# A four-layer graph kernel: bank clearing, first scores, ScalarE work at a layer boundary and adjacency loads put in another order

## The edit

The two bank memsets and two small ones move from layer 0's VectorE program to the very start of VectorE's work. In layer 0's prologue the first scores are issued ahead of the second set of row tiles and of the hidden product of block 2, and the engines around follow that order. At the end of layer 1 ScalarE's pieces for layer 2 (two halves of a normalization, the copy out of the bank, the table load) move to earlier places. In layer 2 each adjacency load is issued three steps ahead instead of two, with the same semaphore waits.

```diff
@@ multi, ScalarE prologue
         evac_rows(0, 0, 0)
+        evac_rows(0, 1, 0)
         copy_we(2, 0, 2)
-        evac_rows(0, 1, 0)
@@ multi
+    def clear():
+        nc.vector.memset(O[:, :], 0.0)
+        nc.vector.memset(WE[:, :], 0.0)
+        nc.vector.memset(shares[:, 0:1], -0.8)
+        nc.vector.memset(shares[:, 1:2], -0.2).then_inc(s["set"], 1)
+    block.clear = clear
@@ multi, VectorE prologue
-        nc.vector.memset(shares[:, 0:1], -0.8)
-        nc.vector.memset(shares[:, 1:2], -0.2)
-        nc.vector.memset(O[:, :], 0.0)
-        nc.vector.memset(WE[:, :], 0.0).then_inc(s["set"], 1)
...
         weights(0, 0, 0, 0)
+        weights(0, 1, 0, 0)
         top_lanes(2, 2)
-        weights(0, 1, 0, 0)
@@ multi, TensorE prologue
         tiles(0, 0, 0)
+        scores(0, 0, 0)
+        tiles(0, 1, 0)
         hidden(2, 0, 2, 0, True)
-        tiles(0, 1, 0)
-        scores(0, 0, 0)
         scores(0, 1, 0)
@@ single, ScalarE step
                 elu(t - 1, (slot - 1) % R8)
+            if known(t) and t == T - 1:
+                later.normalize_half(2, 2)
...
                 column_exp(t + 2, (slot + 2) % R8)
+            if known(t) and t == T - 2:
+                const.sizes(act)
+                later.evac_xt(0, 0)
+                nc.scalar.preload_act_table_set("exp_and_others")
             divide(t, slot)
...
             if known(t) and t == T - 3:
                 const.lengths(act)
                 later.normalize_half(0, 0)
-            if known(t) and t == T - 2:
-                const.sizes(act)
-                later.evac_xt(0, 0)
                 later.normalize_half(1, 1)
-                nc.scalar.preload_act_table_set("exp_and_others")
             if known(t) and t == T - 1:
                 later.evac_xt(1, 1)
                 later.tanh(0, 0)
-                later.normalize_half(2, 2)
@@ relational, GpSimd
-            if not known(t) or t + 2 < T:
-                load_adj(t + 2, (slot + 2) % R8)
+            if not known(t) or t + 3 < T:
+                load_adj(t + 3, (slot + 3) % R8)
             if known(t) and t == 0:
                 before.power(pool, 1)
...
             load_adj(0, 0)
             load_adj(1, 1)
+            load_adj(2, 2)
             layer1.tail()
@@ layers, VectorE
+            l0.clear()
             const.dve(dve)
             l0.dve(dve)
```

## What the kernel has to compute

```python
def _L0(h, adj, W, a):          # 8 heads
    Wh = (h @ W).reshape(b, n, 8, 16).transpose(0, 2, 1, 3)
    e = einsum(Wh, a[:16])[..., :, None] + einsum(Wh, a[16:])[..., None, :]
    e = where(adj == 0, -inf, e); e = where(e >= 0, e, 0.2 * e)
    return softmax(e) @ Wh      # heads joined

def _L1(h, adj, W, a):          # 1 head
    Wh = h @ W.T
    e = leaky_relu((Wh @ a1)[:, :, None] + (Wh @ a2)[:, None, :], 0.2)
    return elu(softmax(where(adj == 0, -9e15, e)) @ Wh)

def _L2(x, adj, ...):           # adj holds 0 and 1, so one relation is left
    h = x @ W_loop.T; g = h @ Wg_loop.T
    return relu(adj_t @ ((h + b_loop) * sigmoid(g + bg_loop)))

def _L3(x, adj, ...):           # 4-head attention, output projection
    ...

x = _layernorm(x + _L0(x, adj)); x = _layernorm(x + _L1(x, adj))
x = _layernorm(x + _L2(x, adj)); x = _layernorm(x + _L3(x, adj))
```

## The kernel as it stood

| what | value |
|---|---|
| median of 3 executions (744.63 to 745.73) | 744.84 us |
| the profiled execution's own time / its span in the trace | 746.21 / 742.2 us |
| PE (TensorE) busy | 687.0 us, 93% of the span |
| VectorE (DVE), ScalarE (ACT), GpSimd (POOL) busy | 83%, 75%, 56% |
| the chain of waits, shares of the span: PE, DVE, issue, ACT | 82%, 8%, 5%, 3% |
| PE busy in 364 to 376 us (boundary of layers 1 and 2), granted clock there | 6.01 of 12 us, 0.72 |
| PE busy in 376 to 388 us, granted clock there | 11.34 of 12 us, 0.86 |
| PE busy in 400 to 412 us (inside layer 2), granted clock there | 12.00 of 12 us, 1.00 |

### One profiled run, no edit

One profiled execution on the slowest core, in us unless ns is written; L12 is line 12 of the kernel. 1 busy time (PEld: TensorE's weight loads), 2 busy tenths in 40 slices (PEclk: granted clock), 3 DMA queues, 4 the chain that ended last, 5 costly groups with the idle time before them and its releaser, 6 DMA issues.

```text
span 742.2 us, 26151 instructions
## 1 busy us (share of the span) xinstructions
PE 687.0 (93%) x8452; PEld 514.2 (69%) x8484; DVE 613.2 (83%) x1782; ACT 553.6 (75%) x1266; POOL 418.4 (56%) x651
## 2 busy tenths in 40 slices
PE   5999999999989899998689999899999999999793
PEld 4677777777756677776478999766666666676562
DVE  2799989989998899999768888877778777778875
ACT  3677777777756799998568999777777777777572
POOL 4677787788776577776251112355464645555431
PEclk9999999999998999999789999999999999999996
DMA  7344344344330123221014333312212222222211
GB/s 222 116 116 112 114 127 113 104 122 124 90 112 5 45 74 84 71 75 53 0 49 122 87 86 72 65 15 46 63 42 49 57 49 57 49 57 44 50 37 51
DMA packets 34909, 56.17 MB, mean 76 GB/s; under 512 B 4388, under 2 KB 10280, under 8 KB 34856
## 3 DMA queue, kind: packets, MB, share of 16 engines
q1 hardware_dynamic: 25208, 42.75, 19.1%
q0 software_dynamic: 9360, 12.62, 9.3%
q10 hardware_dynamic: 288, 0.13, 0.1%
HBM read 51.32 MB, written 8.39 MB: 80 GB/s over the span
## 4 chain that ended last, share of the span: by engine, by line
PE 82%; DVE 8%; issue 5%; ACT 3%; POOL 1%; DMA 1%; DVEq 0%; SPq 0%; ACTq 0%; POOLq 0%
PE banks L746 10%; PE banks L1363 6%; PE banks L733 6%; PE banks L702 5%; PE banks L754 5%; PE banks L1706 5%; PE banks L1724 4%; PE banks L1732 4%; PE banks L1715 4%; PE banks L1690 4%; PE banks L1680 4%; PE banks L1685 4%; PE banks L1131 3%; PE banks L723 3%; PE banks L1119 3%
## 5 line engine op out<-in xcount | busy, mean ns | idle before, releaser
L621 DVE SCALAR_TENSOR_TENSOR pp<-banks,floor,adj 128x1024 f32<-128x1024 f32 x128 | 159.4, 1266 | 5.5 <-PE banks L733 4.5
L1460 POOL TENSOR_TENSOR pp<-pp,adj 128x512 f32<-128x512 f32 x64 | 72.6, 1148 | 129.1 <-ACT pp L1503 129.1
L1503 ACT ACTIVATE pp<-banks,nobound 128x512 f32<-128x512 f32 x128 | 81.4, 695 | 31.1 <-PE banks L1706 31.1
L746 PE MATMUL banks<-pp,yv 128*17 128x128 f32 x2048 | 82.5, 280 | 0.2
L529 ACT COPY rows<-banks 128x640 bf16<-128x640 bf16 x64 | 44.3, 692 | 41.1 <-PE banks L723 40.9
L1363 PE MATMUL banks<-w2b,xt 128*128 128x256 f32 x256 | 63.7, 394 | 4.2 <-ACT xt L1231 4.2
L746 PEld LDWEIGHTS banks<-pp,yv 128*17 128x17 f32 x2048 | 45.5, 97 | 15.0 <-issue 1.5
L733 PE MATMUL banks<-rows 32*128 32x128 bf16 x1024 | 51.4, 221 | 4.1 <-DVE pp L621 4.1
L1363 PEld LDWEIGHTS banks<-w2b,xt 128*128 128x128 f32 x256 | 48.2, 199 | 10.1 <-issue 4.4
L452 POOL TENSOR_TENSOR oo<-turned,rall 128x512 f32<-128x512 f32 x32 | 33.8, 1057 | 35.5 <-DVE rall L627 35.5
L869 POOL TENSOR_TENSOR yres<-oo,x 128x512 f32 (+1 forms) x32 | 40.7, 1270 | 21.7 <-DVE oo L1041 21.7
(11 more groups left out here) (217 smaller groups left out, 1959.9 us busy)
## 6 DMA issues: line engine op xcount, KB each, us to landing
adj<-in_adjt SPq DMA_DIRECT2D x64, 256.0 KB, 2.7
xt<-in_xt SPq DMA_DIRECT2D x32, 256.0 KB, 2.8
x<-in_x SPq DMA_DIRECT2D x32, 256.0 KB, 2.7
adj<-in_adj POOLq DMA_DIRECT2D x32, 256.0 KB, 3.0
out_ngd<-yres SPq DMA_DIRECT2D x32, 256.0 KB, 2.1
adj<-in_adjt POOLq DMA_DIRECT2D x32, 128.0 KB, 3.0
ident<-in_ident ACTq DMA_DIRECT2D x1, 64.0 KB, 2.3
w0t<-in_w0t SPq DMA_DIRECT2D x1, 64.0 KB, 2.1
```

The costliest lines, as they stand in the source:

```text
L621: nc.vector.scalar_tensor_tensor(pp[:, g], S[g % 2][:, :].rearrange("p (h n) -> p h n", n=N), floor[:, slot:slot + 1], adj[:, slot, g:g + ...
L746: ins = nc.tensor.matmul(O[32 * h:32 * h + w, c:c + N], yv[:, slot % 2, g * H + 4 * half + h, :], pp[:, g, 4 * half + h, :], start=True, s ...
L1460: nc.gpsimd.tensor_tensor(pp[:, slot % 2, h], pp[:, slot % 2, h], adj[:, slot], ALU.mult).then_inc(s["pm"], 1)
L1503: nc.scalar.activation(pp[:, slot % 2, h], S[h][:, :], ACT.Exp, bias=k["nobound"][:, :], scale=SCALE).then_inc(s["p"], 1)
```

## A guess before measuring

TensorE was taken to bound the kernel, with 82% of the chain of waits, so only its waits could yield gain. The terms 1.1 + 0.3 + 2.2 + 1.3 + 0.6 = 5.5 us gave 739.3 us, range 736.8 to 741.9.

## Measured

New time over old: 0.9893, so faster.

| what | before | after |
|---|---|---|
| median of 6 executions each | 745.78 us | 738.40 us (736.12 to 740.86) |
| after / before | | 0.9893, 95% interval 0.9865 to 0.9921 |
| the profiled execution's own time / its span | 746.21 / 742.2 us | 740.86 / 736.4 us |

The ratio is taken over all executions, not from the two medians: 0.9893 of 745.78 us is 8.0 us less, with an interval from 5.9 to 10.1 us; the two medians themselves lie 7.4 us apart. The profiled execution after is the slowest of its six, and its trace shows a reason, at the start.

The account below looks back on a forecast made before the run.

Parts of the forecast that it names:

- The bank copy ahead of the division: Boundary of layers 1 and 2: TensorE waits 4.16 us for the copy; moved, the hidden product starts about 2.2 us sooner.
- The third block's half normalization: Boundary of layers 1 and 2: TensorE waits 2.90 us for it; done earlier, about 1.3 us are gained.
- The clock: With less idling it may not fall, and the 3.75 us product would take 1.89: up to 1.9 us more.
- The price on the ELU: One more half normalization, about 0.9 us, ahead of an ELU delays VectorE but hides behind the hidden product.
- The start: Layer 0's prologue: memsets issued first let products begin at about 5.1 instead of 6.29 us, 1.1 gained; earlier scores, 0.3.
- The adjacency loads: A late load holds a gather 0.67 us; issued ahead of the power, it is in time: 0.6 us gained.
- The strongest way to the slow side: Half normalization delays layer 1's last attention, TensorE cools longer, losing 1.9 us; start gains nothing: about 746.5 us; slower, chance 0.03.

Follow-up runs that it names:

- filled start: Against the kernel before: the change with the old score order, TensorE's waits in the first 19 us filled with unread products; 737.07 us against 745.39, ratio 0.9888.

## Looking back

### Why the prediction was right, and where its sizes were off

The forecast was 5.5 us faster, 739.3 us; the change took 738.40 us, 7.4 us less by the medians and 8.0 by the ratio (0.9893). The main cause of the gain is the boundary of layers 1 and 2: ScalarE's moves there alone took 739.61 us against 746.13 (0.9911, interval 0.9889 to 0.9934), 6.6 us. Two things add up there: TensorE's waits for ScalarE became shorter, and TensorE's matmuls behind them ran slow for a shorter time.

- **The bank copy ahead of the division, counted as 2.2 us.** Right in mechanism: TensorE's wait for it went from 4.16 to 1.75 us, 2.4 less. With the copy alone moved (and the sizes and the table load that go with it) the kernel took 741.13 us against 745.39 (0.9940), 4.5 us less, interval 3.1 to 5.8; TensorE's waits in that profile were 2.2 us shorter in sum. So this piece gave more than its wait.
- **The third block's half normalization, counted as 1.3 us.** The wait went from 2.90 to 1.69 us, 1.2 less. Moved alone it gave 2.5 us (742.95 against 745.39, 0.9966), with an interval of 1.1 to 3.9 that reaches from the wait alone to three times as much.
- **The clock, left out of the sum as "up to 1.9 more".** This is the term that was mis-sized. The prediction looked at one slow group of products (3.75 us); behind the two waits four groups ran slow, 9.6 us together, and in two profiles of the changed kernel they took 5.6 and 7.3. From layer 2's first transposes to its first gather TensorE took 17.58 us before, and 10.52 and 11.23 in those two profiles: 7.1 and 6.35 us less, of which the shorter waits are 3.6. With the waits filled by idle products (their results are used nowhere) and nothing moved, the kernel gained 3.0 us (743.52 against 746.27, 0.9960, interval 0.9940 to 0.9980), though the fill was 1.0 us too long. So the boundary cost twice here: once as a wait, and again as a slow stretch behind it. The Trainium skill ("TensorE: Matmul & The Clock Gate", "What's actually happening") says that the clock's default is the slow level and that activity releases it. This agrees with the eight hidden products at the lower level (1.2 GHz; 3.75 us) behind the long wait and at the upper (2.4 GHz; 1.89 us) where it was filled.
- **The price on the ELU, one more half normalization ahead of it, said to hide.** Right. The residual of step T-3 came 0.5 us later relative to its forerunner (4.45 us behind it, before 3.92), and that of step T-1 was 4.9 us ahead of where it would have been by the residual of step T-4.
- **The start, counted as 1.4 us (1.1 for the clearing, 0.3 for the first scores).** This step failed. With the start alone changed the kernel took 746.59 us against 746.13 (1.0007, interval 0.9988 to 1.0026). In the first profile of the changed kernel the clearing let TensorE's first products start 0.78 us sooner instead of 1.1, because the input landed only at 5.5 us. The first weights came sooner, but in a filled start the new order put block 2's hidden products 0.77 us later, and the first residual came 1.04 us later with them. What covers both is the clock: in the ten profiles without a filled start layer 0's first residual starts between 32.33 and 37.18 us, late with the old prologue (36.88) and with the new (37.18). The late ones run at the lower clock until about 30 us, two of them with a short spell of full clock before. With the waits filled it was 30.77 to 31.81 us in four profiles. Whether the new prologue is late more often is open: it was in 3 of 4 profiles (one of them with the scores in their old place), the old one in 1 of 6 with another in between (34.41), too few to tell. That the same program stays slow for a different time in each execution is, in kind, also what the Trainium skill says in the same section, where it calls the cold start variable from run to run; the spread of the times is this case's own.
- **The adjacency loads, counted as 0.6 us.** The late load is gone from the list of TensorE's waits when only the loads are moved, but the time was 745.46 against 746.13 (0.9998, interval 0.9979 to 1.0016), too coarse to show 0.6. In one profile of the whole change 0.53 us came back, as TensorE reached the first gather 3.2 us after its load was issued; in another it came 3.9 us after and waited for none.

The parts add up: 6.6 us at the boundary, none that shows at the start, at most 1.6 from the loads, against 8.0 and 7.5 us by the ratios of the two measurements of the whole change. That the sum came so near is in part luck: the boundary gave 3.1 us more than the 3.5 counted for it, and the 1.4 counted for the start did not come. The strongest way to the slow side, that the half normalization would hold the last attention and TensorE would run slow for longer, did not come: the wait became shorter, and what ran behind it ran slow for a shorter time or not at all.

### What to carry to other kernels

Where the bottleneck engine waits at a boundary between stages, look at the durations of what it runs right behind the wait: if the same instruction takes twice its usual time there, removing the wait can be worth more than its length (here 3.6 us of waits went, and the kernel gained 6.6). Work of a helper engine whose inputs are ready should stand ahead of an instruction in the same queue that has to wait; moving two such pieces paid separately (4.5 and 2.5 us). In a prologue of many short waits, filling them brought the end of the prologue forward in every profile (first residual at 30.8 to 31.8 us, otherwise 32.3 to 37.2). What that is worth in whole kernel time is not settled: with the old order of the scores the filled kernel took 737.07 us and the unfilled one 739.98, with the new order the filled one was at 0.9883 of before and the unfilled one at 0.9893 and 0.9900. Reordering the scores showed no gain.

### What the runs showed of the hardware

The time at which TensorE's clock rises for good at the start varies by about 11 us between executions of one program (matmuls slow until about 19 or until 30 us in two profiles of the changed kernel), and moves layer 0 by about 4 us (first residual at 32.97 and 37.18 us). In six of the ten profiles without a filled start the clock rose earlier for a short spell and fell again: with the start alone changed, four products took 0.76 us at 9.73 us and 1.27 us at 15.11 us. Idle products in the waits bring the rise forward: in the filled start the twelve first products took 1.96 us instead of 3.22. A wait of 1.8 us is followed by slow matmuls in one execution and by fast ones in another (1.66 and 1.13 us for the same eight), with the same work around it; and behind the shortened wait at the boundary the eight hidden products took 1.97 us in one execution of the changed kernel (wait 1.75 us) and 3.01 in another (1.74). So single profiles can differ by a microsecond or more without any cause in the code. And the granted clock of a stretch reads full where it lies ahead of the trace's first record of the clock: there only the durations tell, 1.33 against 0.76 us for the same four products, while in the profile with the start alone changed, which has earlier records, 20 to 30 us reads 0.50.
